# Output projection of a convolutional layer from operands split into high and low halves

## The diff under test

The output weights and the gated channels are split into a high half of type float32r and the low half that is left. The output projection becomes five float32r products into one PSUM tile: high and low weights with the high half, and high weights with the low half of the 128 channels; the 64 rest channels' low and high halves lie in lanes 0 to 63 and 64 to 127 of one tile `g_rest`, whose weights stand twice in the 128 lanes. ScalarE makes the high halves (`gated_high`, `rest_high`), GpSimd the low half of the 128 channels (`gated_low`), VectorE that of the rest (`rest_low`). GELU of the rest writes straight to lanes 64 to 127 of `aside`, and the copy that put the other factor aside is gone. Output projections and sums move one step later. Once, at the start, VectorE splits the weights.

```diff
-            GELU_REST_AT, ASIDE_AT, GELU_AT, GATE_AT = 0, 1, 3, 4
+            GELU_REST_AT, GELU_AT, GATE_AT, REST_LOW_AT = 0, 3, 4, 5
-            OUT_AT = {5: (0, 2), 6: (1, 2), 7: (2, 2), 0: (3, 3), 1: (4, 3), 2: (5, 3)}
-            SUM_AT = {6: (0, 2), 7: (1, 2), 0: (2, 3), 1: (3, 3), 2: (4, 3), 3: (5, 3)}
+            OUT_AT = {6: (0, 2), 7: (1, 2), 0: (2, 3), 1: (3, 3), 2: (4, 3), 3: (5, 3)}
+            SUM_AT = {7: (0, 2), 0: (1, 3), 1: (2, 3), 2: (3, 3), 3: (4, 3), 4: (5, 3)}
...
-            wo = sb("wo", [P, 2, CH])
+            wo_raw = sb("wo_raw", [P, 2, CH])
+            wo_high, wo_low = sb("wo_high", [P, 2, CH], F32R), sb("wo_low", [P, 2, CH], F32R)
...
-            aside = sb("aside", [REST, CW])
+            aside = sb("aside", [P, CW])
+            g_high, g_low, g_rest = (sb(name, [P, CW], F32R) for name in ("g_high", "g_low", "g_rest"))
...
                     if w == 0:
-                        pe.wait_ge(gated, g + 1)
+                        pe.wait_ge(g_cast, 2 * (g + 1))
+                        pe.wait_ge(g_rest_ready, g + 1)
+                        pe.wait_ge(g_low_ready, g + 1)
                     after(pe, summed, g * OUTS + w - 1)
                     to = out_ps[w % 2][:, 0:n]
-                    nc.tensor.matmul(to, wo[:, 0, m * P:(m + 1) * P], y[:, s, 0, from_:from_ + n], start=True, stop=False)
-
-                    nc.tensor.matmul(to, wo[:, 1, m * P:(m + 1) * P], y[:, s, 1, from_:from_ + n],
-                                     start=False, stop=True).then_inc(out_ready, 1)
+                    terms = [(wo_high, 0, g_high), (wo_low, 0, g_high), (wo_high, 1, g_rest), (wo_low, 1, g_rest),
+                             (wo_high, 0, g_low)]
+                    for i, (weights, k, moving) in enumerate(terms):
+                        last = nc.tensor.matmul(to, weights[:, k, m * P:(m + 1) * P], moving[:, from_:from_ + n],
+                                                start=(i == 0), stop=(i == len(terms) - 1))
+                    last.then_inc(out_ready, 1)
...
+                def gated_high(b, c, s):
+                    n = height(c) * W
+
+                    after(act, out_ready, (b * NC + c) * OUTS)
+                    act.wait_ge(freed, b * NC + c + 1)
+                    nc.scalar.copy(g_high[:, 0:n], y[:, s, 0, 0:n]).then_inc(g_cast, 1)
+
+                def rest_high(b, c, s):
+                    n = height(c) * W
+                    act.wait_ge(gated, b * NC + c + 1)
+                    nc.scalar.copy(g_rest[REST:, 0:n], y[REST:, s, 1, 0:n]).then_inc(g_cast, 1)
...
+                        if j == GATE_AT and chunk_at(b, k, 2):
+                            gated_high(*chunk_at(b, k, 2), place(b, odd, 2))
                         if j == POOL_CENTRE_AT and chunk_at(b, k, 1):
                             pool_centre(*chunk_at(b, k, 1), place(b, odd, 1))
+                        if j == GATE_AT and chunk_at(b, k, 2):
+                            rest_high(*chunk_at(b, k, 2), place(b, odd, 2))
                         if transformed(b, k, j - INV_LAG):
                             write_window(b, k, place(b, odd, 0 if j >= INV_LAG else 1), j - INV_LAG)
...
                                 act.wait_ge(tapped, (2 * g + 1) * CHAIN)
-                                nc.scalar.activation(y[0:REST, s, 1, 0:n], y[0:REST, s, 1, 0:n], ACT.Gelu
+                                after(act, gated, g)
+
+                                nc.scalar.activation(aside[REST:, 0:n], y[0:REST, s, 1, 0:n], ACT.Gelu
                                                      ).then_inc(rest_done, 1)
-                            if j == ASIDE_AT:
-                                after(act, gated, g)
-                                nc.scalar.copy(aside[:, 0:n], y[REST:2 * REST, s, 1, 0:n]).then_inc(rest_done, 1)
...
+                def gated_low(b, c, s):
+                    g, n = b * NC + c, height(c) * W
+                    after(pool, out_ready, g * OUTS)
+                    pool.wait_ge(g_cast, 2 * g + 1)
+                    nc.gpsimd.tensor_tensor(g_low[:, 0:n], y[:, s, 0, 0:n], g_high[:, 0:n].bitcast(F32),
+                                            ALU.subtract).then_inc(g_low_ready, 1)
...
                     if chunk_at(b, k, 0):
                         carry(b, k, place(b, odd, 0))
+                    if two:
+                        gated_low(*two, place(b, odd, 2))
                     for i in range(5):
                         if one:
                             add(*one, place(b, odd, 1), i)
...
+                nc.vector.tensor_copy(wo_high[:], wo_raw[:]).then_inc(wo_split, 1)
+                dve.wait_ge(wo_split, 1)
+                nc.vector.tensor_tensor(wo_low[:], wo_raw[:], wo_high[:].bitcast(F32), ALU.subtract).then_inc(wo_split, 1)
...
-                    nc.vector.tensor_tensor(y[0:REST, s, 1, 0:n], y[0:REST, s, 1, 0:n], aside[:, 0:n],
+                    nc.vector.tensor_tensor(y[REST:, s, 1, 0:n], y[REST:, s, 1, 0:n], aside[REST:, 0:n],
                                             ALU.mult).then_inc(gated, 1)
+
+                def rest_low(b, c, s):
+                    g, n = b * NC + c, height(c) * W
+                    dve.wait_ge(g_cast, 2 * g + 2)
+                    after(dve, out_ready, g * OUTS)
+                    nc.vector.tensor_tensor(g_rest[0:REST, 0:n], y[REST:, s, 1, 0:n], g_rest[REST:, 0:n].bitcast(F32),
+                                            ALU.subtract).then_inc(g_rest_ready, 1)
...
+                        if j == REST_LOW_AT and chunk_at(b, k, 2):
+                            rest_low(*chunk_at(b, k, 2), place(b, odd, 2))
```

More of the change, by code:

```diff
@@ L1114, in two_layers @@
             wi_split = sem("f_wi_split")
+            wo_split = sem("f_wo_split")
             x_loaded = sem("f_x")
@@ L1136, in two_layers @@
             gated = sem("f_gated")
+            g_cast = sem("f_g_cast")
+            g_low_ready = sem("f_g_low")
+            g_rest_ready = sem("f_g_rest")
             out_ready = sem("f_out")
@@ L1199, in _ @@
             def _(sp):
-                loads = [(wi_raw[:], win.rearrange("(p t) o -> p t o", t=T)), (wo[:, 0, :], wout[0:P]),
-                         (wo[0:REST, 1, :], wout[P:H2]), (taps[:], wdw1.rearrange("(t p) k -> p t k", p=P)),
+                loads = [(wi_raw[:], win.rearrange("(p t) o -> p t o", t=T)), (wo_raw[:, 0, :], wout[0:P]),
+                         (wo_raw[0:REST, 1, :], wout[P:H2]), (wo_raw[REST:, 1, :], wout[P:H2]),
+                         (taps[:], wdw1.rearrange("(t p) k -> p t k", p=P)),
                          (forward[:], forward_in), (inverse[:], inverse_in),
@@ L1205, in _ @@
                     sp.dma_start(to, source).then_inc(f_weights, 16)
-                sp.wait_ge(f_cleared, 3)
+                sp.wait_ge(f_cleared, 2)
                 def load(b, c):
@@ L1250, in _ @@
             def _(pe):
-                pe.wait_ge(f_weights, 16 * 8)
+                pe.wait_ge(f_weights, 16 * 9)
                 nc.tensor.matmul(banks[:, 7, 0:CH], spread[:], half_filter[:], start=True, stop=True).then_inc(filter_ready, 1)
@@ L1254, in _ @@
                 pe.wait_ge(wi_split, 2)
-                pe.wait_ge(f_cleared, 3)
+                pe.wait_ge(wo_split, 2)
+                pe.wait_ge(f_cleared, 2)
                 def project(b, k, odd, j):
@@ L1314, in _ @@
                 nc.scalar.copy(filt_sb[:], banks[:, 7, 0:CH]).then_inc(filter_ready, 1)
-                act.wait_ge(f_weights, 16 * 8)
-                act.wait_ge(f_cleared, 3)
+                act.wait_ge(f_weights, 16 * 9)
+                act.wait_ge(f_cleared, 2)
                 def normalise(b, c, t):
@@ L1421, in _ @@
                 pool.wait_ge(f_cleared, 2)
-                nc.gpsimd.memset(wo[REST:, 1, :], 0.0).then_inc(f_cleared, 1)
-                pool.wait_ge(f_cleared, 3)
                 def split_low(b, c, s, t):
@@ L1476, in _ @@
             def _(dve):
-                dve.wait_ge(f_weights, 16 * 8)
+                dve.wait_ge(f_weights, 16 * 9)
                 dve.wait_ge(filter_ready, 2)
@@ L1506, in gate @@
                     nc.vector.tensor_tensor(y[:, s, 0, 0:n], acc[:, 0:n], y[:, s, 0, 0:n], ALU.mult).then_inc(freed, 1)
-                    dve.wait_ge(rest_done, 2 * g + 2)
+                    dve.wait_ge(rest_done, g + 1)
                     dve.wait_ge(freed, g + 1)
-                    nc.vector.tensor_tensor(y[0:REST, s, 1, 0:n], y[0:REST, s, 1, 0:n], aside[:, 0:n],
+                    nc.vector.tensor_tensor(y[REST:, s, 1, 0:n], y[REST:, s, 1, 0:n], aside[REST:, 0:n],
                                             ALU.mult).then_inc(gated, 1)
+                def rest_low(b, c, s):
[4 more added lines that the diff above has]
+                                            ALU.subtract).then_inc(g_rest_ready, 1)
                 def add_residual(b, c, s, w):
```

## What the kernel has to compute

```python
def _L1_conv_ref(x, fft_filter, w_in, w_dw, w_out):
    t = jnp.einsum('bchw,oc->bohw', x, w_in)                     # 384 -> 384 channels
    tp = t.reshape(b, hid, hb, P, wb, P)                         # patches of 8 x 8
    tf = jnp.fft.rfft2(tp, axes=(3, 5)) * fft_filter[None, :, None, :, None, :]
    t = jnp.fft.irfft2(tf, s=(P, P), axes=(3, 5)).reshape(b, hid, h, w)
    t = jax.lax.conv_general_dilated(t, w_dw, ..., feature_group_count=hid)   # 3 x 3, depthwise
    x1, x2 = (t[:, :hid // 2], t[:, hid // 2:])
    g = jax.nn.gelu(x1, approximate=False) * x2                  # 192 channels
    return jnp.einsum('bchw,oc->bohw', g, w_out)                 # 192 -> 384 channels

x = x + _L0_conv_ref(_gn(x), ...)
x = x + _L1_conv_ref(_gn(x), ...)
```

## The kernel as it stood

| | |
|---|---|
| time, median of 3 runs (lowest to highest) | 4247.03 us (4240.44 to 4250.15) |
| the profiled execution, its span | 4247.43 us, 4245.6 us |
| granted TensorE clock, mean of the span | 0.958 |
| busy share of the span: PE, DVE, ACT, POOL | 87%, 81%, 61%, 61% |
| one chunk of the second layer, forward transform at 3505.14 us to the same eight steps later, 3541.47 us | 36.3 us |
| VectorE's product of the 64 rest channels (L1510), mean of one | 1218 ns |

### Profiler output for the unedited kernel

One profiled execution on the slowest core, in us unless ns is written; L12 is line 12 of the kernel. 1 busy time (PEld: TensorE's weight loads), 2 busy tenths in 40 slices (PEclk: granted clock), 3 DMA queues, 4 the chain that ended last, 5 costly groups with the idle time before them and its releaser, 6 DMA issues. The chain is left out here.

```text
span 4245.6 us, 61707 instructions
## 1 busy us (share of the span) xinstructions
PE 3672.7 (87%) x20334; PEld 3016.7 (71%) x20334; DVE 3445.4 (81%) x3518; ACT 2608.8 (61%) x3754; POOL 2606.2 (61%) x1176
## 2 busy tenths in 40 slices
PE   0299999999988999999999348889599998999997
PEld 0188888888867888888888237777466765766664
DVE  7589999999986999999999556666378888688888
ACT  0077777877775778777787400000477777777774
POOL 0166767667674667676776324444477777677775
PEclk9999999999988999999999669999799999999998
DMA  8412212121211121221111148897323333233332
GB/s 348 174 52 74 73 60 68 58 74 59 74 53 57 58 68 58 73 74 58 68 58 60 37 172 314 325 340 283 113 103 133 123 130 134 106 132 127 126 133 93
DMA packets 202290, 501.07 MB, mean 118 GB/s; under 512 B 18612, under 2 KB 97348, under 8 KB 195780
## 3 DMA queue, kind: packets, MB, share of 16 engines
q1 hardware_dynamic: 189252, 447.49, 29.6%
q10 hardware_dynamic: 12800, 50.33, 2.9%
HBM read 307.16 MB, written 152.87 MB: 108 GB/s over the span
## 5 line engine op out<-in xcount | busy, mean ns | idle before, releaser
L739 DVE SCALAR_TENSOR_TENSOR banks<-u,taps,banks 128x1024 f32<-128x1024 f32 (+2 forms) x1428 | 1698.8, 1223 | 202.4 <-ACT banks L549 182.4
L671 POOL TENSOR_TENSOR pool_y<-pool_y,product 128x1024 f32<-128x1024 f32 (+1 forms) x544 | 1242.2, 2284 | 389.3 <-ACT product L549 321.7
L435 PE MATMUL banks<-x_high,wq_high 128*128 128x512 f32 x1728 | 730.1, 423 | 56.0 <-POOL x_low L657 29.8
L1439 POOL TENSOR_TENSOR f_y<-f_y,f_product 128x1024 f32<-128x1024 f32 (+1 forms) x272 | 617.5, 2270 | 188.6 <-ACT f_product L1358 161.9
L435 PE MATMUL banks<-x_high,wq_low 128*128 128x512 f32 x1728 | 687.1, 398 | 0.0
L435 PE MATMUL banks<-x_low,wq_high 128*128 128x512 f32 x1728 | 685.6, 397 | 0.0
L1498 DVE SCALAR_TENSOR_TENSOR banks<-f_u,taps,banks 128x1024 f32<-128x1024 f32 (+1 forms) x510 | 626.6, 1229 | 8.9 <-ACT banks L1358 1.2
L549 ACT ACTIVATE product<-u,taps 128x1024 f32<-128x1024 f32 (+1 forms) x544 | 600.6, 1108 | 2.9 <-POOL pool_y L671 2.5
L451 PEld LDWEIGHTS banks<-u,lead_diag 128*128 128x128 f32 x4644 | 557.9, 191 | 23.6 <-DVE gram L721 1.6
L537 ACT COPY u<-banks 128x512 f32<-128x512 f32 x576 | 338.1, 587 | 382.5 <-PE banks L435 382.3
L451 PE MATMUL banks<-u,lead_diag 128*128 128x128 f32 x4644 | 559.9, 275 | 1.3 <-DVE gram L721 1.3
(11 more groups left out here) (127 smaller groups left out, 6667.7 us busy)
## 6 DMA issues: line engine op xcount, KB each, us to landing
st_x<-in_x SPq DMA_DIRECT2D x16, 3072.0 KB, 10.1
a_x<-in_x SPq DMA_DIRECT2D x32, 1536.0 KB, 7.6
vs<-v_scratch SPq DMA_DIRECT2D x32, 1536.0 KB, 12.9
p_x<-in_x SPq DMA_DIRECT2D x32, 1536.0 KB, 8.3
x_scratch<-p_x ACTq DMA_DIRECT2D x32, 1536.0 KB, 11.8
f_xw<-x_scratch SPq DMA_DIRECT2D x32, 1536.0 KB, 6.7
f_xr<-x_scratch SPq DMA_DIRECT2D x30, 1536.0 KB, 6.7
out<-f_xr SPq DMA_DIRECT2D x30, 1536.0 KB, 5.6
```

The lines of the kernel that those rows point to most:

```text
L435: last = nc.tensor.matmul(up[h], w[:, k, t * P:(t + 1) * P], xp[:, s, k, h * HALF:(h + 1) * HALF], start=(k == 0 and i == 0), stop=(k == T ...
L671: nc.gpsimd.tensor_tensor(to, to, product[:, i % PRODUCTS, 0:r1 * W], ALU.add).then_inc(pooled, 1)
L739: nc.vector.scalar_tensor_tensor(image(to, r0, r1), shifted(t, tap, r0, r1), taps[:, t, tap:tap + 1], image(acc[d % 2], r0, r1), ALU.mult, ...
L1439: nc.gpsimd.tensor_tensor(to, to, product[:, i % PRODUCTS, 0:height(c) * W], ALU.add).then_inc(pooled, 1)
```

## Expected

TensorE set the pace, with waits; afterwards the gate-to-gate loop sums to about 34 us. At 34.4 us a chunk, 60 us saved in all, less a few for weight splitting and later drain: 4190 us, range 4150 to 4245.

## Measured

Change in run time: +1.2%.

The changed kernel takes 4297.1 us (median; 4292.5 to 4306.0) against 4248.2 us: 1.0121 times as long, 95% interval 1.0100 to 1.0142. The profiled execution after has a span of 4293.7 us, 48 us more than before. The first layer is not the cause: the second layer's first instruction on a chunk starts at 2995.7 us after and at 3003.3 us before.

What follows compares the result with a forecast made beforehand.

Steps and rivals of the forecast that it cites:

- each output projection costs 1.72 us: Second layer, TensorE: a step with an output projection takes 4.62 us, one without 2.90 us, so a projection costs 1.72 us.
- the split form saves 0.56 us of it: Output projection on TensorE: five split products of 512 columns take 1.16 us, 0.56 us less than two full-precision ones.
- 3.4 us less for a chunk: TensorE, second layer: cheaper projections save 3.4 us a chunk, 107 us over 32 chunks, if nothing else held.
- ScalarE's and GpSimd's loop: Second layer: gate, casts, first tap product, eight GpSimd adds, two splits, GELU, gate sum to about 34 us, against 32 before.
- room by share: Added work off TensorE: ScalarE, VectorE and GpSimd can take it, being busy 195, 204 and 186 of 250 us.
- priced at 1.2 us: VectorE, second layer: the one added subtraction takes 1.2 us.
- The casts delay the window copy by 2.1 us: ScalarE after the gate: two casts of about 1.05 us precede the window copy; TensorE's 0.91 us wait grows about 2.1 us.
- the step without an output projection takes part of that back: TensorE, step of the window copy: no output projection follows there any more, which recovers part of the longer wait; unsized.
- A chunk takes 34.4 us: Second layer after the change: a chunk takes 34.4 us, 1.9 us less than before, 60 us less in all.
- the exchange after the gate: Slower case, chance 0.13: casts and three engines' exchange hold TensorE over 5 us every chunk, exceeding 3.4 us saved; about 4290 us.

## Looking back

### Why the prediction was wrong

The main cause of the slowdown: the change lengthens VectorE's way from the gate (its product with the GELU) to the next chunk's first tap from 6.5 to 9.5 us, by two casts that stand on ScalarE in front of what VectorE, TensorE and GpSimd wait for there. That costs 95 us: the kernel took 4297.1 us with the casts and subtractions, 4201.7 us with the split products and none of this added work. Against it stand the 43 us that the cheaper products bring, together with the copy that is gone and the projections that moved by a step, which no run separates from them.

Two chains run side by side on that way: casts, then VectorE's new subtraction for the rest channels (`rest_low`); and casts, ScalarE's window copy, TensorE's inverse transform. With `rest_low` left out and the copy ahead of the casts the way took 5.7 us, but only 40 of the 95 us came back (4256.7 us), since by the trace a third chain, from the casts over ScalarE's products and GpSimd to TensorE, held the rest of the chunk. With both subtractions left out and the casts behind the first product 72 us came back (4225.1 us); the cause of the last 23 us is open.

- **TensorE sets the pace before the change, each output projection costs 1.72 us, and the split form saves 0.56 us of it.** Right in size: a step of TensorE with a projection went from 4.62 to 4.06 us.
- **3.4 us less for a chunk, 107 us in all, if nothing else held.** The condition failed first. With the products alone a chunk went only from 36.3 to 34.8 us, because the next floor stood 1.5 us behind TensorE: from first tap to gate 28.3 us, where VectorE's list and the chain over GpSimd's adds end together, and from gate to first tap 6.5 us. The prediction set the floor by ScalarE's and GpSimd's loop alone, at 34 us, and never summed VectorE's list.
- **VectorE, ScalarE and GpSimd have room by share, 186 to 204 of 250 us busy.** This is the step that failed. VectorE was idle for 18% before, 6.3 us in the waits of one chunk, but 4.6 of these lay inside its list (3.0 after the gate, 1.5 between two rounds of taps); only 1.7 us lay ahead of the gate, and the cheaper products alone used up 1.5 of them. Its new subtraction was priced at 1.2 us; in the trace VectorE stands 3.43 us in front of it, waiting for ScalarE's second cast, and then takes 2.40 us beside GpSimd, with the taps of the next chunk behind it.
- **The casts delay the window copy by 2.1 us, and the step without an output projection takes part of that back.** TensorE's wait grew from 0.91 to 2.79 us, near the forecast, but nothing was taken back where it counts: VectorE's taps wait for the inverse transform that this copy feeds. With `rest_low` left out and the copy still behind the casts, the first tap came 9.3 us after the gate, where it came after 6.5 us before, and the kernel took 4284.8 us.
- **A chunk takes 34.4 us, held by the loop over casts, first product, GpSimd's adds, GELU and gate.** That loop exists and was put too low: it left out GpSimd's waits for ScalarE's products inside it. The row of GpSimd's adds before the change has 105.7 us of them ahead of 204 adds, about 4 us for the eight adds of a chunk. In the changed kernel they are 2.5 and 1.0 us in a chunk of 37.8 us, the first because ScalarE itself waits 2.7 us for VectorE's eighth tap: the loop runs through VectorE's list. With `rest_low` gone and the window copy first, the chunk took 36.9 us (4256.7 us), with TensorE waiting 2.2 us for GpSimd's split of the next input. Leaving out GpSimd's own new subtraction of 2.4 us as well changed nothing (4255.6 us); putting the casts behind the first product gave 31 us (4225.1 us).
- **It would end slower, at about 4290 us, if the exchange after the gate held TensorE over 5 us in every chunk.** The place was right, the engine was not, and that the time came out near is luck: the forecast of 4290 us takes 3.4 us of gain and over 5 us of hold for a chunk, where 1.5 and 3.0 us were measured. TensorE's long wait was 2.8 us. VectorE was the one held, for 5.8 us from the end of its filter to the end of `rest_low`, and TensorE had left the path: 2% of the span in the chain that ended last, after 14%.

No single move undoes it. With the window copy put ahead of the casts alone the kernel took 4295.6 us; with `rest_low` put behind three taps, 4356.2 us.

### What to carry to other kernels

When a change takes work from the engine that sets the pace, find out how far the next one stands behind it by summing that engine's list around one period, waits for its loop included; its idle share tells little. Work that is added right after a point where several engines meet is paid by all that waits there, so price it at its place in the list, and put it behind what the others need. Where taking away one suspect changes little, take away two: chains of nearly equal length hide each other.

### What the runs showed of the hardware

By the lengths of their rows, a VectorE operation on two SBUF operands waited here for the GpSimd operation beside it, and the next GpSimd operation for VectorE's. `rest_low`, VectorE's subtraction of 64x1024, started at 3537.54 us while GpSimd's `g_low` ran (3536.61 to 3538.96 us), and ended at 3540.03 us, 1.07 us after `g_low`; the product of the same size (L1510 before the change) takes 1.22 us. GpSimd's next add, begun at 3539.34 us, then took 2.96 us instead of 2.39, and ended 2.27 us after `rest_low`. VectorE and GpSimd after the change:

```profile
3537.54 2.49 DVE L1556 TENSOR_TENSOR g_rest<-f_y,g_rest 64x1024 fp32r<-64x1024 f32 x1 [3.34 <-ACT g_rest L1404]
```

```profile
3536.61 2.35 POOL L1489 TENSOR_TENSOR g_low<-f_y,g_high 128x1024 fp32r<-128x1024 f32 x1
...
3539.34 2.96 POOL L1466 TENSOR_TENSOR f_y<-f_y,f_product 128x1024 f32<-128x1024 f32 x1 [0.39 <-issue]
```

With `rest_low` behind three taps, amid GpSimd's adds, it took 3.40 us. The taps (one operand in PSUM) kept their 1.28 us next to the same adds. The Trainium skill, "SBUF — State Buffer", section "SBUF: two separate sides", says that VectorE operations with two SBUF inputs and GpSimd operations that read SBUF take a shared pair of ports as "an exclusive lock, not a bandwidth split", held for the whole instruction. The trace agrees: the later one ends about one own length after the earlier (1.07 us for 1.22, 2.27 us for 2.39).

TensorE's granted clock was 1.00 throughout the stretch 3500 to 3536 us before. After, it fell to 0.54 in 3500 to 3502 us and 0.61 in 3502 to 3504 us, close to its lower level of 1.2 GHz, right behind the 2.79 us wait for the window copy. In this kernel it cost nothing that can be seen: chunks in which it fell took 37.7 to 38.1 us, the four in which it stayed at 1.00 37.7 to 37.8. It did cost where `rest_low` was left out and the first tap waited for TensorE: with the clock at 0.50 the six matmuls of the inverse transform took 1.62 us instead of 0.91, and the first tap came about 0.7 us later.
